# Attention and mixture of experts on one core: two shared passes inside attention's last slots, with five smaller moves

## Chip, cores, metric
One core of one Trainium2 chip runs the whole kernel as one program. The metric is the device time in microseconds; the times are medians of several runs.

## What is computed
A differential attention layer with residual and layer norm, then a top-2 mixture of 8 experts with a shared expert, residual and layer norm, over 32 sequences of 256 tokens of 128 channels. All in float32.

```python
q1, k1, q2, k2 = heads(x @ w)           # 16 heads of 8 channels
v = heads(x @ v_w)                      # 16 heads of 16 channels
att = softmax(causal(q1 k1^T / sqrt(8))) - lam * softmax(causal(q2 k2^T / sqrt(8)))
y = (att @ v), normalized per head, * (1 - LAMBDA_INIT)
x1 = layernorm(x + y @ c_w)
top_w, top_i = top_k(x1 @ gate_w + gate_b, 2); gw = softmax(top_w)
out = sum over the two experts: gw * (gelu(x1 @ w1[e] + b1[e]) @ w2[e] + b2[e])
shared = gelu(x1 @ ws1 + bs1) @ ws2 + bs2
result = layernorm(x1 + out + shared)
```

## The kernel before
The program is written engine by engine, with semaphores by hand. It has two blocks, one after the other, and the end of a block holds every engine until all are done.

**Attention** (`attention`) goes over i = 0 to B + 3 = 35 and in each i over 12 slots s. Work of several batches is interleaved: maxima of the scores of batch i, exponentials of batch i - 1 (`exponential`, L648, one per slot, from the one pair of banks `exp_pair`), attend and transposes of batches i - 1 and i - 2, the projection, norm and x1 of batches i - 3 and i - 4, and the q, k, v parts of batch i + 1. A product in near float32 is made as three float32r matmuls of high and low halves (`product3`). For q and k the halves are parts: ScalarE copies the product out of PSUM rounded (`high_part`, L605). For q TensorE then subtracts it within the bank by a matmul with minus the identity (`take_high`, L959) and ScalarE copies what is left (`low_q`, L609); for k VectorE subtracts (`low_k`, L799). SyncE spreads the parts over the stacks' rows by DMA (L417, L425). The maxima are transposed (`shift`, L1036) and copied as `shift_rows` (L621), and ScalarE itself issues the DMA that sends them into the q stack (`send_shift`, L626) one slot after.

**Routing** goes by groups of four batches: `choose` in six parts, `rank`, `share_out`, `place_records`, `name_slots` on VectorE and TensorE, then 16 indirect DMAs on GpSimd (`scatter`, L130) that put tokens into regions by expert. Seven of eight groups are routed in attention. In i = 33 to 35 no scores are left, only the rest of batches 29 to 31 and the scatters of group 6.

**The feed-forward** (`feed_forward`) makes 55 passes of 512 tokens, each of HC = 4 hidden chunks (numbered c = 4q + k): up(c) (three matmuls), Gelu (L1481), h_hi (L1484) on ScalarE, h_lo (L1602) on VectorE, down(c) (three matmuls), and for a pass turn x (L1640), x_hi, x_lo, yt (`save_y`, L1556, on VectorE), turn out (L1670) and the row (L1567 for experts, L1570 for shared passes). TensorE's order is turn_x(q + 1) at k = 0, turn_out(q - 1) at k = 1, up(c + 2), down(c). First come SH = 6 shared passes, then NB = 39 expert blocks, then the 10 other shared passes. The last routing group is handled at the head of this block: `choose` on VectorE ahead of all, `exp_gap` on ScalarE, the placing in chunk 0, and `plan_blocks` (which block belongs to which expert, and the biases by block, L1516 to L1546) in one piece in chunk 2. SyncE waits for `table_done`, blanks the ends of the regions (L1340), loads the weights of four blocks (L1321), then the rows of four blocks, then both in turn.

**Results.** GpSimd stores each block's rows by four indirect DMAs (`store_rows`, L1421). After the last one, results are loaded in 16 groups; GpSimd adds them (y_both L1433, res L1437) and computes rstd (L1446), VectorE makes the sums (L1577 to L1584) and shift (L1589), ScalarE normalizes (L1463). Chunks (q, 1) and (q, 3) from q = 48 on each carry one result group (`ended`), 14 in all; two groups come after the last pass.

## Time and profile before

| | |
|---|---|
| median of 3 runs | 1395.39 us (1394.59 to 1397.1) |
| profiled execution | 1396.14 us, its span 1394.2 us |
| TensorE busy | 1214.3 us, 87% |
| VectorE busy | 1047.4 us, 75% |
| ScalarE busy | 963.4 us, 69% |
| GpSimd busy | 902.7 us, 65% |
| chain that ended last | TensorE 15%, VectorE 8%, ScalarE 5% of the span |

Busy shares are averages over the whole span, and the stages differ; so the profile is read by stage: windows first, then the timeline where a window is empty, and the chain of waits for the rhythm of a stage. Busy time of TensorE counts pipelined matmuls up to their modelled ends.

### The profile page before, as it was taken

What the parts mean: (1) busy time and instruction counts of PE and PEld (TensorE: products, weight loads), DVE (VectorE), ACT (ScalarE), POOL (GpSimd) and SP (SyncE); (2) the same over time, 40 slices, a digit from 0 to 9 for tenths busy, and PEclk for the clock granted to TensorE, in tenths of its full rate; (3) what the DMA queues carried; (4) which work ended last, traced back from release to release, by engine and by line L of the source; (5) the groups of instructions that cost most, each with busy time, mean ns of one, the idle gap of its engine ahead of it and who ended that gap; (6) DMA issues with size and microseconds to landing.
All of it is one profiled execution on the core that took longest, in us unless ns stands there. A gap on an engine that the chain in (4) does not pass through costs nothing. (4 is left out here: it accounts for less than half of the span.)

```text
span 1394.2 us, 31271 instructions
## 1 busy us (share of the span) xinstructions
PE 1214.3 (87%) x10633; PEld 811.8 (58%) x10633; DVE 1047.4 (75%) x2377; ACT 963.4 (69%) x1516; POOL 902.7 (65%) x1447
## 2 busy tenths in 40 slices
PE   4899999999999989999999999833899999999873
PEld 3545655655555655565565565422677777777642
DVE  4678878978977977987987987424666666666897
ACT  1367777877776776777777776512688888888776
POOL 1156675688688687788778778663235555555576
PEclk9699999999999999999999998856899999999997
DMA  4222332232333233133233221013636666663453
GB/s 144 93 74 86 111 110 75 101 133 77 124 110 107 79 126 116 64 132 114 95 110 130 71 83 57 19 41 102 231 135 217 230 227 230 230 228 107 143 159 102
DMA packets 112230, 171.51 MB, mean 123 GB/s; under 512 B 13157, under 2 KB 61207, under 8 KB 106954
## 3 DMA queue, kind: packets, MB, share of 16 engines
q1 hardware_dynamic: 100554, 149.42, 31.4%
q0 software_dynamic: 9088, 16.94, 3.6%
q10 hardware_dynamic: 2432, 3.15, 0.6%
q8 instruction: 88, 1.44, 0.4%
q14 instruction: 68, 0.56, 0.1%
HBM read 78.83 MB, written 38.97 MB: 84 GB/s over the span
## 5 line engine op out<-in xcount | busy, mean ns | idle before, releaser
L815 DVE TENSOR_REDUCE maxima<-pair 128x2 f32<-128x512 f32 (+1 forms) x768 | 492.7, 683 | 132.0 <-PE pair L1023 130.7
L648 ACT ACTIVATE probs<-pair 128x1024 f32<-128x1024 f32 x384 | 392.9, 1023 | 93.2 <-PE pair L1012 89.8
L509 POOL TENSOR_SCALAR_AFFINE_SELECT probs<-probs 128x512 f32<-128x512 f32 (+1 forms) x384 | 300.9, 793 | 186.6 <-ACT probs L648 184.4
L1004 PE MATMUL pair<-k_stack,q_stack 31*128 31x256 f32 (+1 forms) x2048 | 221.3, 312 | 68.1 <-ACT probs L648 40.4
L1004 PEld LDWEIGHTS pair<-k_stack,q_stack 31*128 31x128 f32 x2048 | 152.5, 190 | 174.6 <-DVE maxima L815 120.4
L1421 POOL DMA_INDIRECT y_dram<-y_row,xin x156 | 154.4, 990 | 153.0 <-DVE y_row L1567 112.9
L1602 DVE TENSOR_TENSOR h_lo<-h,h_hi 128x512 fp32r<-128x512 f32 x220 | 165.5, 756 | 85.5 <-ACT h_hi L1484 85.5
L1012 PE MATMUL pair<-q_stack,k_stack 32*128 32x128 f32 (+1 forms) x2048 | 220.2, 313 | 3.9 <-ACT probs L648 3.8
L1063 PE MATMUL pair<-probs,v_aug 128*32 128x512 f32 (+1 forms) x2048 | 200.0, 510 | 0.0
L1023 PE MATMUL pair<-causal,ident_bf 128*128 128x256 bf16 (+1 forms) x768 | 183.9, 322 | 0.0
L632 ACT ACTIVATE y_sb<-pair 128x512 f32<-128x512 f32 x128 | 76.6, 598 | 114.4 <-PE pair L1063 114.4
L130 POOL DMA_INDIRECT xs_dram<-rec,slot_i x128 | 129.5, 1012 | 39.4 <-issue 25.1
L1012 PEld LDWEIGHTS pair<-q_stack,k_stack 32*128 32x128 f32 x2048 | 148.7, 190 | 7.9 <-ACT probs L648 4.1
L1484 ACT ACTIVATE h_hi<-h 128x512 fp32r<-128x512 f32 x220 | 139.0, 632 | 7.0
L1063 PEld LDWEIGHTS pair<-probs,v_aug 128*32 128x32 f32 x2048 | 54.6, 111 | 115.8 <-issue 102.9
L1481 ACT ACTIVATE h<-pair,bias_block 128x512 f32<-128x512 f32 x156 | 106.0, 680 | 0.1
L1455 ACT ACTIVATE x_hi<-pair 128x512 fp32r<-128x512 f32 x55 | 32.9, 598 | 84.5 <-PE pair L1640 84.5
L1074 PE MATMUL pair<-ident,y_sb 128*128 128x128 f32 x512 | 80.9, 281 | 2.1 <-ACT y_sb L632 2.0
L1631 PE MATMUL pair<-h_hi,w_block 128*128 128x512 f32 x156 | 65.9, 423 | 4.7
L1074 PEld LDWEIGHTS pair<-ident,y_sb 128*128 128x128 f32 x512 | 57.4, 143 | 21.4 <-ACT y_sb L632 10.7
L1631 PE MATMUL pair<-x_hi,w_block 128*128 128x512 f32 x156 | 68.3, 438 | 0.0
L1023 PEld LDWEIGHTS pair<-causal,ident_bf 128*128 128x128 bf16 x768 | 43.9, 98 | 37.2 <-issue 2.2
(209 smaller groups left out, 2392.7 us busy)
## 6 DMA issues: line engine op xcount, KB each, us to landing
w_block<-w_dram SPq DMA_DIRECT2D x39, 1024.0 KB, 5.0
q_stack<-part_hi SPq DMA_DIRECT2D x64, 256.0 KB, 2.7
k_stack<-part_hi SPq DMA_DIRECT2D x64, 256.0 KB, 2.9
xin<-xs_dram SPq DMA_DIRECT2D x39, 260.0 KB, 4.7
q_stack<-part_lo SPq DMA_DIRECT2D x32, 256.0 KB, 2.9
k_stack<-part_lo SPq DMA_DIRECT2D x32, 256.0 KB, 3.3
w_block<-y_dram SPq DMA_DIRECT2D x16, 512.0 KB, 4.4
w_dram<-fw_hi SPq DMA_DIRECT2D x9, 512.0 KB, 3.2
```

Source lines behind the costliest of these rows:

```text
L509: nc.gpsimd.affine_select(out=v, in_=v, compare_op=ALU.is_ge, fill=0.0, base=0, pattern=[[0, v.shape[1]], [1, P]], channel_multiplier=-1). ...
L648: nc.scalar.activation(probs[s // 6][:, s % 6].rearrange("p b q -> p (b q)"), exp_pair[:].rearrange("p b q -> p (b q)"), ACT.Exp, scale=SC ...
L815: nc.vector.reduce_max(dst, src, AX.X).then_inc(max_done, 1)
L1004: mm(max_bank[(c + b) % 3][:, a * w:(a + 1) * w], q[r, g, at:at + P], k[r, g, m * T:m * T + w], start=(a == 0), stop=False, skip_group_che ...
L1012: last = mm(exp_pair[:, b, a * w:(a + 1) * w], k[r, g, at:at + P], q[r, g, at:(m + 1) * T], start=(a == 0), stop=(a == (3 if both else 1)) ...
L1023: mm(dst, ident_bf[:], causal[:].unsqueeze(1).broadcast_to([P, dst.shape[1], P]), start=False, stop=True, skip_group_check=True).then_inc( ...
L1063: last = mm(dst, v_aug[n % 4][:, kt, 4 * g + u, :], rhs, start=(kt == 0), stop=(kt == 1))
L1074: last = nc.tensor.transpose(m_bank[:, k * P:(k + 1) * P], y_sb[g % 2][:, k * P:(k + 1) * P], ident[:])
L1421: nc.gpsimd.indirect_dma_start(y_dram[:], bass.IndirectOffsetOnAxis(ap=x[:, k, C:C + 1].bitcast(I32), axis=0), y_row[b % 2][:, k, :], None ...
L1484: nc.scalar.activation(h_hi[c % 4][:], h[c % 4][:], ACT.Copy).then_inc(hi_done, 1)
L1602: nc.vector.tensor_sub(h_lo[c % 4][:], h[c % 4][:], h_hi[c % 4][:]).then_inc(lo_done, 1)
L1631: mm(dst, a_lo, b_hi, start=first, stop=False)
```

## The change
- There is one block: `feed_forward` now returns a program for each engine as a generator, and attention's engines run it on. Its first eight steps (two shared passes, `EARLY = 2`) are taken one by one at the places `passing` of attention's last slots, and the rest after attention. Until pass 2 `down` uses one bank. To make room, buffers of both parts overlap in `late` memory.
- The last group's `choose` goes to chunks 8 to 10, its `exp_gap` to chunk 10, its rank to chunk 11, the placing to chunk 12, and `plan_blocks` is cut in pieces, one per chunk from 13 on. SyncE waits for `blocks_planned`, after the fourth piece, and no more for the biases.
- SH = 8 shared passes stand before the expert blocks, and 8 after them. Result groups go with chunks from q = 49 on: 12 in all, four after the last pass.
- k's low half is made as q's: `take_high(n, 1)` on TensorE and `low_part(n, 1)` on ScalarE, in slot 6; `low_k` is gone from VectorE.
- SyncE issues `send_shift`, in slots 1 and 8, in its own order.
- SyncE loads the weights of two blocks, the rows of two blocks, and then weights and rows in turn.
- In the shared passes after the experts ScalarE writes yt (`save_late_y`, Identity with the bias), not VectorE.

```diff
-        with ExitStack() as own:
-            attention(...)
-        feed_forward(nc, sb, sem, banks, ident, bias, route, t)
+        programs = lambda: feed_forward(nc, sb, sem, banks, ident, bias, late, route, t)
+        attention(nc, sb, sem, pairs, ident, bias, late, route, t, programs)
...
+    passing = [(B + 1, 4), (B + 1, 8), (B + 1, 10), (B + 2, 0), (B + 2, 5), (B + 2, 10), (B + 3, 0), (B + 3, 4)]
...
+            later = ffn.sync(sp)
             for i in range(B + 4):
+                if i == B:
+                    sp.wait_ge(exp_ready, 2 * SLOTS * (B - 2))
+                    sp.wait_ge(x1_stored, 16 * (B - 4))
+                    next(later)
...
+                    if s == 1 and live(i - 1):
+                        send_shift(i - 1, 1)
+                    if s == 8 and live(i):
+                        send_shift(i, 0)
...
-            def low_q(n):
-                act.wait_ge(part_left, n + 1)
-                nc.scalar.activation(part_lo[0][:], y_bank, ACT.Copy).then_inc(q_part_done, 1)
+            def low_part(n, j):
+                act.wait_ge((q_part_left, k_part_left)[j], n + 1)
+                nc.scalar.activation(part_lo[j][:], (y_bank, n_bank)[j], ACT.Copy
+                                     ).then_inc((q_part_done, k_part_done)[j], 1)
...
                     if s == 5 and live(i + 1):
                         high_part(i + 1, 1)
-                        low_q(i + 1)
+                        low_part(i + 1, 0)
+                    if s == 6 and live(i + 1):
+                        low_part(i + 1, 1)
...
+                    if (i, s) in passing:
+                        next(later)
+            for _ in later:
+                pass
...
-            def low_k(n):
-                dve.wait_ge(part_hi_done, 2 * n + 2)
-                nc.vector.tensor_sub(part_lo[1][:], n_bank, part_hi[1][:]).then_inc(k_part_done, 1)
...
-            def take_high(n):
+            def take_high(n, j):
 
-                pe.wait_ge(part_hi_done, 2 * n + 1)
-                mm(y_bank, minus_ident[:], part_hi[0][:], start=False, stop=True, skip_group_check=True
-                   ).then_inc(part_left, 1)
+                pe.wait_ge(part_hi_done, 2 * n + j + 1)
+                mm((y_bank, n_bank)[j], minus_ident[:], part_hi[j][:], start=False, stop=True, skip_group_check=True
+                   ).then_inc((q_part_left, k_part_left)[j], 1)
...
-    SH = 6
-    LATE = 3
+    SH = 8
+    EARLY = 2
+    FIRST = HC * EARLY
...
-    late = [(q, k) for q in range(SH + NB + LATE, PASSES) for k in (1, 3)]
+    late = [(q, k) for q in range(SH + NB + 2, PASSES) for k in (1, 3)]
...
+        load_block_weights(0)
+        load_block_weights(1)
+        sp.wait_ge(zero_stored, 16 * (E + 1))
+        for r in (LAST - 1, LAST):
+            route.all_sent(sp, r)
+        load_block(0)
+        load_block(1)
+        for b in range(2, NB):
+            load_block_weights(b)
+            load_block(b)
...
+        def save_late_y(q):
+
+            act.wait_ge(down_done, HC * (q + 1))
+            act.wait_ge(out_turned, q - 1)
+            nc.scalar.activation(yt[q % 2][:], down_bank(q), ACT.Identity, bias=bias[:, CH:CH + 1]
+                                 ).then_inc(late_yt_saved, 1)
...
+                if k == 0 and 1 <= q <= BEHIND:
+                    save_y(q - 1)
+                if FIRST <= c < FIRST + 3:
+                    for part in range(2):
+                        route.choose(dve, LAST, 2 * (c - FIRST) + part)
+                if c == FIRST + 4:
+                    route.share_out(dve, LAST)
+                    route.place_records(dve, LAST, rank_ps)
+                    route.name_slots(dve, LAST)
+                if c > FIRST + 4:
+                    next(plan, None)
```

## Rows read from the trace of the kernel before

**Rows 1.** Windows: length, busy of PE, PEld, DVE, ACT, POOL, clock, DMA, GB/s
```profile
900.00:920.00 20.00, 12.52 (x93) 6.81 (x91) 7.80 (x37) 6.14 (x12) 9.66 (x26) 0.76 0.07 20
920.00:940.00 20.00, 5.65 (x22) 4.16 (x22) 1.33 (x6) 3.71 (x9) 15.54 (x22) 0.50 0.16 51
...
1180.00:1200.00 20.00, 19.65 (x96) 15.15 (x95) 14.08 (x21) 16.10 (x27) 11.55 (x12) 1.00 0.65 222
...
1320.00:1340.00 20.00, 12.88 (x57) 8.71 (x57) 19.73 (x52) 15.18 (x32) 14.13 (x11) 1.00 0.54 162
```

**Rows 2.** Timeline, 912 to 960 us: start, us, engine, line, operation [idle before, releaser]
```profile
939.77 1.02 PE L1115 MATMUL pair<-gate_w,xrt 128*128 128x8 f32 x4 [0.47 <-ACT xrt L675]
...
942.98 0.96 POOL L130 DMA_INDIRECT xs_dram<-rec,slot_i  x1 [0.30 <-issue]
...
953.44 0.22 DVE L150 TENSOR_REDUCE top<-logits 128x8 f32<-128x64 f32 x1 [12.45 <-PEq L396]
```

**Rows 3.** Timeline, 956 to 980 us, the head of the feed-forward
```profile
956.37 0.23 DVE L170 TENSOR_TENSOR both<-picked 128x64 bf16<-128x64 f32 x1
956.52 1.12 PE L1640 MATMUL pair<-ident,xin 128*128 128x128 f32 x4 [15.73 <-DMA xin<-x_dram]
...
958.28 1.28 ACT L1481 ACT_TABLE_LOAD   x1
...
962.41 0.69 DVE L1602 TENSOR_TENSOR h_lo<-h,h_hi 128x512 fp32r<-128x512 f32 x1 [3.42 <-ACT h_hi L1484]
...
964.66 0.17 DVE L205 CAST slot_i<-slot 128x16 int32<-128x16 f32 x1
...
966.89 0.22 DVE L1516 CAST steps<-steps_i 128x128 f32<-128x128 int32 x1
...
978.81 1.28 DVE L1602 TENSOR_TENSOR h_lo<-h,h_hi 128x512 fp32r<-128x512 f32 x2
...
979.54 0.80 PE L1631 MATMUL pair<-h_hi,w_shared 128*128 128x512 f32 x1 [10.41 <-DVE h_lo L1602]
```

**Rows 4.** Chain of waits that ended last, in order of time: start, us, what
```profile
1161.38 0.69 ACT h L1481
...
1168.24 0.69 ACT h L1481
```

**Rows 5.** Timeline, 623 to 629 us: slots 5 to 8 of one batch in attention
```profile
623.96 0.60 ACT L609 ACTIVATE part_lo<-pair 128x512 fp32r<-128x512 f32 x1
...
624.11 0.69 DVE L799 TENSOR_TENSOR part_lo<-pair,part_hi 128x512 fp32r<-128x512 f32 x1 [0.73 <-ACT part_hi L605]
...
625.62 0.35 PE L1004 MATMUL pair<-k_stack,q_stack 31*128 31x256 f32 x1 [0.54 <-ACT probs L648]
...
626.20 1.02 ACT L648 ACTIVATE probs<-pair 128x1024 f32<-128x1024 f32 x1 [0.17 <-PE pair L1012]
...
628.47 0.55 ACTq L626 DMA_DIRECT2D q_stack<-shift_rows  x1
```

**Rows 6.** Timeline of GpSimd, 1272 to 1392 us
```profile
1288.57 0.98 POOL L1421 DMA_INDIRECT y_dram<-y_row,xin  x1 [2.00 <-DVE y_row L1567]
...
1300.16 1.29 POOL L1433 TENSOR_TENSOR y_both<-w_block 128x512 f32<-128x512 f32 x1 [6.74 <-DMA w_block<-y_dram]
...
1310.92 1.04 POOL L1446 TENSOR_TENSOR rstd<-veps,minus_half 128x4 f32<-128x4 f32 x1 [4.40 <-DVE veps L1584]
...
1381.78 1.02 POOL L1446 TENSOR_TENSOR rstd<-veps,minus_half 128x4 f32<-128x4 f32 x1 [1.50 <-DVE veps L1584]
...
1385.81 1.02 POOL L1446 TENSOR_TENSOR rstd<-veps,minus_half 128x4 f32<-128x4 f32 x1
```

**Rows 7.** Timeline of VectorE, 1315 to 1319 us, in the last passes
```profile
1315.72 0.74 DVE L1556 TENSOR_SCALAR yt<-pair,bias 128x512 f32<-128x512 f32 x1
...
1316.98 1.52 DVE L1602 TENSOR_TENSOR h_lo<-h,h_hi 128x512 fp32r<-128x512 f32 x1
1318.42 1.24 DVE L1589 SCALAR_TENSOR_TENSOR shift<-mv,rstd 128x4 f32<-128x4 f32 x1
```

More of the change, by code:

```diff
@@ L735, in _ @@
                         route.exp_gap(act, route_at(i + 1))
+                    if (i, s) in passing:
+                        next(later)
+            for _ in later:
+                pass
         @block.vector
@@ L908, in _ @@
                         nc.vector.tensor_copy(bias[:], n_bank[:, 0:CH + NE]).then_inc(bias_saved, 1)
[L909 to L911 removed]
+                    for off in (-1, 0):
+                        if (off, s) in choices and route_at(i - off) is not None:
+                            route.choose(dve, route_at(i - off), choices[off, s])
                     if s == 2 and route_at(i) is not None:
@@ L917, in _ @@
                         route.name_slots(dve, route_at(i))
+                    if (i, s) in passing:
+                        next(later)
+            for _ in later:
+                pass
         @block.tensor
@@ L1125, in _ @@
             pe.wait_ge(consts_ready, 2)
+            later = ffn.tensor(pe)
             turn_x(0)
@@ L1179, in _, with feed_forward @@
                         transpose_y(i - 1, 1)
-def feed_forward(nc, sb, sem, banks, ident, bias, route, t):
+                    if (i, s) in passing:
+                        next(later)
+            for _ in later:
+                pass
+class Programs:
+    pass
+def feed_forward(nc, sb, sem, banks, ident, bias, late, route, t):
     NE = E + 1
@@ L1200, in feed_forward @@
     w_shared = sb("w_shared", [P, 2, WC], F32R)
-    w_block = [sb(f"w_block{i}", [P, 2, WC], F32R) for i in range(WS)]
+    w_block = [late(f"w_block{i}", [P, 2, WC], 8 * i, F32R) for i in range(WS)]
     xin = [sb(f"xin{i}", [P, TT, ROW]) for i in range(XS)]
@@ L1237, in feed_forward @@
     y_sum = [sb(f"y_both{i}", [P, TT, C]) for i in range(2)]
-    res = [sb(f"res{i}", [P, TT, C]) for i in range(RING)]
+    res = [late(f"res{i}", [P, TT, C], 32 + 2 * i) for i in range(RING)]
     stats = sb("stats", [P, TT, 6])
@@ new lines, in scalar, with high_x, normalize @@
+    def scalar(act):
+        def high_x(q):
+            act.wait_ge(xt_ready, q + 1)
+            wait(act, up_ready, HC * (q - 1))
+            nc.scalar.activation(x_hi[q % 2][:], xt_bank, ACT.Copy).then_inc(xh_done, 1)
+        def save_late_y(q):
[3 more added lines that the diff above has]
+                                 ).then_inc(late_yt_saved, 1)
+        def normalize(g):
+            act.wait_ge(res_ready, g + 1)
+            if g >= 2:
+                act.wait_ge(out_stored[g % 2], 16 * (g // 2))
+            for k in range(TT):
+                last = nc.scalar.activation(out_sb[g % 2][:, k, :], res[g % RING][:, k, :], ACT.Identity,
+                                            scale=rstd[g % RING][:, k:k + 1], bias=shift[g % RING][:, k:k + 1])
+            last.then_inc(out_done, 1)
+        high_x(0)
+        for q in range(PASSES):
+            for k in range(HC):
+                c = HC * q + k
+                act.wait_ge(up_ready, c + 1)
+                wait(act, lo_done, c - 3)
@@ new lines, in scalar @@
+                if k == 0 and q > BEHIND:
+                    save_late_y(q - 1)
+                if k == 0 and q + 1 < PASSES:
+                    high_x(q + 1)
+                if c == FIRST + 2:
+                    route.exp_gap(act, LAST)
+                g = ended.get((q, k))
+                if g is not None and g >= 2:
+                    normalize(g - 2)
+                yield
+        save_late_y(PASSES - 1)
+        for g in range(max(ENDED - 2, 0), NG):
+            normalize(g)
```

725 lines of the change are left out of this document (349 added, 376 removed).

## The prediction

> **What bounds the kernel now.** I read the table of 20 us windows first [rows 1]. It shows three stages. In attention and in the expert passes TensorE is busy nearly all the time (19.65 of 20 us between 1180 and 1200); at the very end VectorE is (19.73 of 20 us between 1320 and 1340, TensorE 12.88); and between 900 and 980 nobody is: TensorE works 12.52 us of one window and 5.65 us of the next. The timeline of that hole comes second [rows 2]. Attention's last work on TensorE is the gate of batch 31 at 939.8. GpSimd's queue of scatters is done at 943.9, and the two blocks' boundary holds everybody until 953.4. Then the feed-forward starts from nothing [rows 3]: turn x at 956.5, first h_lo at 962.4, and at 966.9 VectorE begins the plan of the blocks in one piece and reaches its next h_lo at 978.8, so TensorE stands still for 10.41 us before down(3) at 979.54. From there the chain of waits repeats every 6.86 us (1161.38 to 1168.24) [rows 4]: one pass of four hidden chunks, so a chunk is 1.715 us. The last seven passes run at another rhythm, seen on GpSimd [rows 6]: rstd to rstd 5.45 us on average (1310.92 to 1381.78 in 13 steps).
>
> The sum is made against the profiled execution: span 1394.2, time 1396.14 us, which is 0.75 above the median 1395.39 of the runs.
>
> **The two shared passes in pieces, no boundary.** Eight chunks (two passes) go between attention's slots from (33, 4) on, that is from about 911 us. What they bring TensorE: 48 matmuls of 512 columns and three to five sets of transposes. The granted clock is at its lower level in that stage (0.50 between 920 and 940 [rows 1]), where such a matmul takes twice its share of a chunk; a chunk at the higher level is 1.715 us with six matmuls, so I take some 3.2 us for one in the hole, 26 us in all. TensorE is idle about 19.5 us between 911 and 941 (5 + 14.35 + 0.2, from the windows). Latencies that it can't fill: the first piece is a whole chain (transposes, x_hi, x_lo, two ups, h, h_hi, h_lo, 956.52 to 963.1 in rows 3, 6.6 us), in which TensorE stands idle about half, and later attention's own z, rstd, x1 chain of batch 31, which now starts later because project_out(31) stands behind pieces in TensorE's order; I count 8 us. So attention ends on TensorE about 941 + 26 + 8 - 19.5 = 955.5, take 956, and down(8) is next, at once. Before, down(3) came at 979.54. **Gain: 23.5 us and five chunks, 8.6 us: 32 us.** Ends: were every piece hidden, 941 (gain 47); were each of the eight pieces a serial chain of its own, some 4 us longer in half of the cases, 970 (gain 18).
>
> **The plan in pieces.** It doesn't vanish. VectorE's work for the last route is choose, 3.2 us (953.44 to 956.6), shares, places and slots, 1.7 us (963.1 to 964.8), and the plan, 12.0 us (966.9 to 978.8) [rows 2, 3]: 17 us, now spread over chunks 8 to 21. A chunk loads VectorE with 14.08/20 x 1.715 = 1.2 us at most, 1.1 as its instructions overlap at their ends, so 14 chunks leave it 14 x 0.6 = 8.4 us. The excess, 8.6 us, stands before h_lo and so before down(); TensorE's lead of up() chunks takes about 1 of it once. exp_gap in chunk 10 now stands between Gelus, so the table is loaded twice more, 2 x 1.28 us [rows 3], mostly under VectorE's own delay: 0.6. **Loss: 8.2 us**, ends 2 and 12. The expert weights and rows are asked for after chunk 16 and needed by chunks 28 to 32, some 20 us later; GpSimd's 16 scatters at 1.27 us apart take 20 us from chunk 12 on. Both fit, by about 8 us; loading in turn (two weights, two rows, and so on) has the first two blocks there sooner and costs nothing beyond.
>
> **The attention loop.** Per batch VectorE loses one 128x512 subtraction, 0.69 us; TensorE gains one matmul of 512 columns (0.24 us by its share of a chunk) and ScalarE one copy, 0.60 us [rows 5]. In slots 5 to 7 ScalarE is the crowded engine: scores(7) waited 0.54 us for its exponential. But that exponential stands ahead of the new copy, and the copy only pushes the next one, from 626.20 to at most 626.8. What follows, heads' transposes and scores(8), waited for xT_lo and the maxima, which VectorE now reaches 0.69 us earlier. So 0 in these batches; the ends are +0.5 us for each of 32 batches (most of ScalarE's 0.60 shows: 16 us) and -0.3 (VectorE was the limit where routing runs: -10 us). shift rows: ScalarE's issue of 0.55 us at 628.47 lay under an exponential, so taking it away gains 0. On SyncE it stands behind the spreads of the next batch, ahead of the loads of the expert weights and of x_res; that x_res now waits for the shift of slot 1, and has until slot 9. Its readers are six slots away: 0. SyncE's 1 MB of shared weights and six groups of x1, asked for at batch 32, lie under the last scores: 0.
>
> **The end.** The last expert row is written at 1288.5 (GpSimd's first store of it 1288.57 [rows 6]), and from it the kernel needs 105.7 us: 38 chunks with 14 of 16 results among them, two after. Now it is 30 chunks with 12 results among them, four after. The first result is on hand 14.5 us after that row (y_both 1300.16 to 1301.45, and a res that I take as somewhat longer, to 1303), but chunk (49, 1) comes 7 x 1.715 = 12.0 us after it: VectorE waits, and the first rstd comes at about +18.0, as GpSimd also has the second result to add first. Then 11 steps. They were 5.47 and 5.86 us by turns. h_lo took 1.52 us instead of 0.69 beside GpSimd's y_both, and shift 1.24 instead of 0.15: the two engines stand in each other's way, and a step is GpSimd's rstd, y_both and res followed by VectorE's shift and sums. yt (0.74 us [rows 7]) stood in every second step; without it h_lo is through before y_both, and shift isn't stuck behind res, so I take 4.5 to 5.8 by turns, 5.15: 56.7 us. Then the end as before, 12.4 us (1381.78 to 1394.2), and two more results at 4.0 us (1381.78 to 1385.81), 8.1. Sum 18.0 + 56.7 + 12.4 + 8.1 = 95.2, 10.5 less than before; but at the plain pace eight chunks fewer would be 13.7 less. **Loss: 3.2 us**, ends -1 and +7.
> By the Trainium skill, page "SBUF — State Buffer", section "Who interferes with whom", a VectorE instruction with two inputs in SBUF and a GpSimd instruction that reads SBUF exclude each other, and one with at most one such input stays outside. That speaks against moving yt, which reads PSUM: it never held GpSimd up. The 1.52 us row agrees; by that rule alone steps would stay at 5.45, which is the second rival's number.
>
> **Sum:** 1396.1 - 32.1 + 8.2 + 0 + 3.2 = 1375.4; less the 0.75, about 1375.
>
> **The rivals.**
> (A) The pieces are the delay: TensorE's, ScalarE's and VectorE's orders couple, and each of the four pieces after the first waits for an attention step that waits for a piece; attention ends at 966 to 970, and 1385 to 1389 results. For it: batch 31's chain through three engines and GpSimd's queue. Against it: the engines are over half idle there.
> (B) The end keeps its steps at 5.45, as the exclusion and not yt sets them, and sum(0) waits in full: 1375 + 11 x 0.3 + 1 = 1379.
> (C) VectorE was the limit in the batches with routing, and its 0.69 us comes back there, with the hole as forecast: 1375 - 8 = 1367, and down to 1360 if the pieces are hidden too.
> (D) Slower: ScalarE's copy of k's low half shows in full in every batch, because each exponential waits for its one pair of banks and the scores for the exponential. Its price is 0.60 us on ScalarE and 0.24 us on TensorE, 32 x 0.84 = 27 us: 1375 + 27 = 1402. It decides from 0.62 us per batch on, where 32 x 0.62 eats the 20 us. Against it: scores(7)'s exponential precedes the copy.
> (E) The change doesn't do what it says: the eight pieces run, but the stage after them is held by the last scatters, so experts start late. GpSimd is done some 8 us ahead; if that is wrong, 1383.
>
> **How the numbers follow.** Forecast 0.37 (1370 to 1381 with its own bounds), A 0.15, B 0.14, C 0.20, D 0.08, of which 0.05 ends above 1398.2 and 0.03 costs half of it, E 0.06. The range 1360 to 1392 leaves out D and a little of C. A measurement of this kernel can tell 0.2%, 2.8 us: faster (below 1392.6) 0.91, same 0.04, slower 0.05.
>
> **What would show it.** Right: no 9.5 us hole before the feed-forward; TensorE's 10.41 us wait at L1602 gone and in its place waits of some 0.6 us at each of 14 chunks; down(8) near 956; batches still 26 us apart; steps of 4.5 and 5.8 us between GpSimd's rstd; four results after the last pass. Wrong: batches at 26.5 us or more (D), or 25.5 (C); steps all 5.45 (B); gate(31) after 965 (A); a wait of TensorE for xin or w_block at the first expert block (E).

## The result and the profile after

The changed kernel takes 1358.95 us (median of 4 runs, 1356.97 to 1363.23), the kernel before beside it 1394.99 us (1394.33 to 1397.1): ratio 0.9746, interval 0.9727 to 0.9764. That is 36 us saved where 20 were forecast, and 1 us below the range. Span of the profiled execution: 1356.9 us.

The page of the changed kernel: busy time, then TensorE's and VectorE's tenths and the granted clock in 40 slices of 34 us.
```profile
span 1356.9 us, 31330 instructions
...
PE 1216.4 (90%) x10665; PEld 813.6 (60%) x10665; DVE 1015.0 (75%) x2337; ACT 979.9 (72%) x1558; POOL 897.7 (66%) x1447
...
PE   5899999999999999999999999886899999999872
...
DVE  4678778978977977887887887534866667666696
...
PEclk9799999999999999999999999778999999999996
```
TensorE's busy time is what it was (1214.3 before) in a span 37 us shorter, so what went is idle time. VectorE has 32 us less work, ScalarE 17 more.

Windows of the changed kernel, the counterpart of [rows 1]: the hole, the expert passes, the end.
```profile
900.00:920.00 20.00, 15.56 (x59) 11.49 (x57) 6.70 (x19) 9.04 (x16) 10.39 (x24) 0.74 0.09 27
920.00:940.00 20.00, 12.73 (x44) 9.01 (x45) 5.65 (x13) 8.35 (x16) 11.24 (x18) 0.74 0.13 42
940.00:960.00 20.00, 15.61 (x79) 10.60 (x78) 15.31 (x49) 15.65 (x25) 8.06 (x16) 1.00 0.19 58
960.00:980.00 20.00, 15.77 (x70) 10.69 (x69) 18.41 (x37) 11.09 (x18) 12.76 (x13) 1.00 0.59 195
980.00:1000.00 20.00, 19.64 (x95) 15.26 (x94) 13.59 (x20) 16.63 (x27) 0.00 (x0) 1.00 0.62 223
...
1300.00:1320.00 20.00, 14.77 (x67) 10.38 (x66) 19.73 (x53) 18.47 (x38) 16.43 (x13) 1.00 0.54 158
```
TensorE works 12.7 us of the emptiest window instead of 5.65, and from 980 on it is full. Between 960 and 980 VectorE is busy 18.41 us: that is the plan.

The timeline of the changed kernel around the hole, for [rows 2, 3]: start, us, engine, line, operation [idle before, releaser].
```profile
899.67 0.63 PE L1707 MATMUL pair<-ident,xin 128*128 128x128 f32 x4
...
923.49 0.50 PE L1698 MATMUL pair<-x_hi,w_shared 128*128 128x512 f32 x1 [3.80 <-ACT h L1538]
...
941.46 0.61 PE L1147 MATMUL pair<-gate_w,xrt 128*128 128x8 f32 x4 [0.47 <-ACT xrt L705]
...
942.22 0.96 POOL L130 DMA_INDIRECT xs_dram<-rec,slot_i  x1 [0.30 <-issue]
...
944.25 0.21 DVE L150 TENSOR_REDUCE top<-logits 128x8 f32<-128x64 f32 x1
...
944.39 0.50 PE L1698 MATMUL pair<-h_hi,w_shared 128*128 128x512 f32 x1 [1.09 <-DVE yt L1620]
...
966.20 0.50 PE L1698 MATMUL pair<-h_hi,w_shared 128*128 128x512 f32 x1 [1.01 <-DVE h_lo L1667]
...
975.64 0.50 PE L1698 MATMUL pair<-h_hi,w_shared 128*128 128x512 f32 x1 [0.97 <-DVE h_lo L1667]
```
The first piece starts at 899.7 and TensorE still waits between pieces, for 3.80 us at 923.5; attention's last gate is at 941.5, and the 9th chunk's first down matmul (down(8)) follows 3 us later. The single wait of 10.41 us in [rows 3] is replaced by nine waits of 0.4 to 1.1 us for h_lo between 948 and 978, 6.6 us in all.

GpSimd's timeline of the changed kernel, for [rows 6]: the first store of the last expert row, the first sum, and rstd of the results.
```profile
1265.73 0.98 POOL L1473 DMA_INDIRECT y_dram<-y_row,xin  x1 [2.01 <-DVE y_row L1631]
...
1276.52 1.29 POOL L1485 TENSOR_TENSOR y_both<-w_block 128x512 f32<-128x512 f32 x1 [5.95 <-DMA w_block<-y_dram]
...
1282.21 1.04 POOL L1498 TENSOR_TENSOR rstd<-veps,minus_half 128x4 f32<-128x4 f32 x1
...
1302.55 1.02 POOL L1498 TENSOR_TENSOR rstd<-veps,minus_half 128x4 f32<-128x4 f32 x1
1303.54 1.29 POOL L1485 TENSOR_TENSOR y_both<-w_block 128x512 f32<-128x512 f32 x1
1304.91 1.62 POOL L1489 TENSOR_TENSOR res<-racc,y_both 128x512 f32<-128x512 f32 x1
1308.04 1.40 POOL L1498 TENSOR_TENSOR rstd<-veps,minus_half 128x4 f32<-128x4 f32 x1 [1.50 <-DVE veps L1648]
1309.41 1.50 POOL L1485 TENSOR_TENSOR y_both<-w_block 128x512 f32<-128x512 f32 x1
1310.99 1.31 POOL L1489 TENSOR_TENSOR res<-racc,y_both 128x512 f32<-128x512 f32 x1
1312.41 1.02 POOL L1498 TENSOR_TENSOR rstd<-veps,minus_half 128x4 f32<-128x4 f32 x1
...
1337.34 1.02 POOL L1498 TENSOR_TENSOR rstd<-veps,minus_half 128x4 f32<-128x4 f32 x1 [1.50 <-DVE veps L1648]
```
The steps are 5.49 and 4.37 us by turns. Only the longer one waits for VectorE (1.50 us for veps); the shorter has no wait at all. Five of the eleven steps are of the shorter kind.

**Anchors.** To say in which stage a time arises, I read the same five points in every profile (us): the copy of x1 of batch 0 and of batch 28 (ScalarE, L670 before, L700 after), the start of TensorE's last gate, and the first store of the last expert row, then the span. Batch 28 is the 29th, counted from 0; the expectations below call the same copy that of batch 29.

| kernel | batch 0 | batch 28 | last gate | last row | span |
|---|---|---|---|---|---|
| before | 152.30 | 897.61 | 939.77 | 1288.57 | 1394.2 |
| after | 148.24 | 886.60 | 941.46 | 1265.73 | 1356.9 |
| after once more (g4_again) | 150.62 | 892.54 | 947.57 | 1271.83 | 1363.2 |
| k's half undone (f1_noklow) | 152.88 | 904.77 | 957.67 | 1281.97 | 1373.1 |
| the same again (h3_noklow2) | 152.37 | 899.16 | 954.04 | 1278.54 | 1368.5 |
| no pieces (f4_nopieces) | 149.83 | 889.83 | 931.07 | 1274.68 | 1364.5 |
| plan whole (g2_plan_whole) | 149.60 | 889.39 | 943.96 | 1275.58 | 1366.5 |
| loads not in turn (g3_loads) | 149.36 | 889.37 | 942.33 | 1271.14 | 1362.6 |
| yt on VectorE (g1_yt_dve) | 150.28 | 888.69 | 943.55 | 1267.80 | 1364.5 |

The profile of after is 11.0 us ahead at batch 28. The forecast had 0 there.

### The profile page after: what moved, and what is told of

Its sections match the earlier page's. It is cut to its first block, busy times and chain, and to the rows that moved or that the text cites. A ratio compares the mean times of both kernels' runs of the same rounds, so it can differ in the third digit from the quotient of the medians.

```text
span 1356.9 us, 31330 instructions
## 1 busy us (share of the span) xinstructions
PE 1216.4 (90%) x10665; PEld 813.6 (60%) x10665; DVE 1015.0 (75%) x2337; ACT 979.9 (72%) x1558; POOL 897.7 (66%) x1447
## 4 chain that ended last, share of the span: by engine, by line
PE 56%; ACT 14%; issue 10%; POOL 10%; DVE 9%; DMA 1%; SPq 0%; ACTq 0%; POOLq 0%; DVEq 0%
PE pair L1095 12%; PE pair L1036 8%; PE pair L1055 7%; PE pair L1698 5%; PE pair L1044 4%; PE pair L1700 4%; PE pair L1699 4%; ACT probs_late L678 3%; PE pair L1106 3%; DVE h_lo L1667 3%; DVE maxima L845 3%; ACT h L1538 2%; ACT h_hi L1541 2%; PE pair L1129 2%; POOL res L1489 2%
## 5 line engine op out<-in xcount | busy, mean ns | idle before, releaser
L543 POOL TENSOR_SCALAR_AFFINE_SELECT probs_early<-probs_early 128x512 f32<-128x512 f32 (+1 forms) x192 | 151.5, 794 | 127.8 <-ACT probs_early L678 126.7
L678 ACT ACTIVATE probs_early<-pair 128x1024 f32<-128x1024 f32 x192 | 195.8, 1020 | 50.4 <-PE pair L1044 48.7
L1667 DVE TENSOR_TENSOR h_lo<-h,h_hi 128x512 fp32r<-128x512 f32 x220 | 157.7, 720 | 93.2 <-ACT h_hi L1541 93.1
L678 ACT ACTIVATE probs_late<-pair 128x1024 f32<-128x1024 f32 x192 | 198.1, 1032 | 30.0 <-PE pair L1044 29.2
L543 POOL TENSOR_SCALAR_AFFINE_SELECT probs_late<-probs_late 128x512 f32<-128x512 f32 (+1 forms) x192 | 149.7, 789 | 54.3 <-ACT probs_late L678 52.9
L1095 PE MATMUL pair<-probs_early,v_aug 128*32 128x512 f32 (+1 forms) x1024 | 100.7, 513 | 0.0
L1095 PE MATMUL pair<-probs_late,v_aug 128*32 128x512 f32 (+1 forms) x1024 | 95.8, 492 | 0.0
```

The costliest lines, as they stand in the source:

```text
L543: nc.gpsimd.affine_select(out=v, in_=v, compare_op=ALU.is_ge, fill=0.0, base=0, pattern=[[0, v.shape[1]], [1, P]], channel_multiplier=-1). ...
L678: nc.scalar.activation(probs[s // 6][:, s % 6].rearrange("p b q -> p (b q)"), exp_pair[:].rearrange("p b q -> p (b q)"), ACT.Exp, scale=SC ...
L1095: last = mm(dst, v_aug[n % 4][:, kt, 4 * g + u, :], rhs, start=(kt == 0), stop=(kt == 1))
L1667: nc.vector.tensor_sub(h_lo[c % 4][:], h[c % 4][:], h_hi[c % 4][:]).then_inc(lo_done, 1)
```

## The experiments

**k's low half and the shift rows, each alone on the kernel before.** e1_klow makes k's low half as the change does; e2_shift moves `send_shift` to SyncE; e3_both does both.

```diff
 e1_klow, on the kernel before
-                nc.vector.tensor_sub(part_lo[1][:], n_bank, part_hi[1][:]).then_inc(k_part_done, 1)
+                mm(n_bank, minus_ident[:], part_hi[1][:], ...)            # TensorE, slot 6
+                nc.scalar.activation(part_lo[1][:], n_bank, ACT.Copy)     # ScalarE, slot 6
 e2_shift, on the kernel before
-                act.dma_start(q_stack[...], shift_rows[o][:])             # ScalarE, slots 2 and 8
+                sp.dma_start(q_stack[...], shift_rows[o][:])              # SyncE, slots 1 and 8
```


> The kernel before with k's low half alone made by TensorE and ScalarE. The changed kernel reached the x1 copy of batch 29 some 11.0 us earlier than the kernel before (886.60 against 897.61 us), 4.1 of it before the first copy and 7.0 in the batches between. Theory V (VectorE was the limit in the batches with routing and shared the delay of every clock dip; its 0.69 us per batch comes back): 6 to 8 us faster than before, in the batches between. Theory S (the gain is the shift rows' issue leaving ScalarE): within 1.5 us of before. The recorded forecast for this edit was 0.

> The kernel before with the shift rows' DMA alone issued by SyncE. Theory V: within 1 us of before in the batches, as the 0.55 us issue lay under an exponential; at most 3 us at the start, where ScalarE's issue of the first shift rows took 1.12 us and the first exponential stood behind it. Theory S: 7 to 11 us faster.

> The kernel before with both edits. Both theories: 10 to 12 us faster than before, if nothing else of the change works in attention; under 8 would say that another edit (the buffers' places, the loads) has a part.

Measured, beside 1394.33 us: e1 1385.99 us, ratio 0.9945 (0.9923 to 0.9966); e2 1395.24, 1.0007 (0.9992 to 1.0022); e3 1385.79, 0.9934 (0.9915 to 0.9954). So k's low half alone gives 8 us, the shift rows nothing, and together they give what the first gives, 8.5 us, less than the 10 to 12 expected. The trace of e1 has batch 0 at 149.81 and batch 28 at 889.58: 2.5 us at the start and 5.5 us in the batches.

Where in the batches: the groups of TensorE's instructions between 160 and 880 us, before, e1 and after: line, operation x count | busy, mean ns | idle time before them and by whom it was ended.
```profile
L1004 PE MATMUL pair<-k_stack,q_stack 31*128 31x256 f32 (+1 forms) x1722 | 181.6, 306 | 44.7 <-ACT probs L648 32.4 <-DVE maxima L815 9.2
```
```profile
L1002 PE MATMUL pair<-k_stack,q_stack 31*128 31x256 f32 (+1 forms) x1716 | 180.1, 305 | 37.9 <-ACT probs L650 29.4 <-DVE maxima L816 4.8 <-issue 0.3
```
```profile
L1036 PE MATMUL pair<-k_stack,q_stack 31*128 31x256 f32 (+1 forms) x1716 | 180.3, 305 | 37.1 <-ACT probs_late L678 18.5 <-ACT probs_early L678 9.9 <-DVE maxima L845 4.8
```
The scores wait about 7 us less in both kernels that have the new low half, 4.4 of it for VectorE's maxima and the rest for the exponentials.

**Seven shared passes first instead of eight** (e4_sh7: `SH = 7`).


> The changed kernel with 7 shared passes ahead of the experts and 9 after, so 14 results go with chunks and 2 after. A result after the last pass costs 3.75 us (rstd to rstd), a pass with two results 9.85, a plain pass 6.86: 9.85 - 2 x 3.75 - 6.86 = -4.5 us. The blocks' rows are asked for behind the last scatter at about 978 us and land near 984, while pass 7's rows would be wanted at about 982: 2 us lost. Expected 2.5 us faster than the changed kernel (1356.5 against 1359); if the load is later than that, equal or slower.

Expected 2.5 us faster than the change, it is 4 us slower: 1363.18 us (1361.25 to 1364.54; 0.9775, 0.9753 to 0.9797). From the copy of batch 28 (889.56) to the end its profile takes 471.3 us, the change's 470.3 and 470.7, so the gain is absent, and about 1 us of the loss is this edit's. TensorE comes to the first expert block before its rows do:
```profile
988.40 1.12 PE L1707 MATMUL pair<-ident,xin 128*128 128x128 f32 x4 [5.56 <-DMA xin<-xs_dram]
```

**k's low half undone in the changed kernel** (f1_noklow: `low_k` back on VectorE, `take_high(n, 1)` and `low_part(n, 1)` out).


> The changed kernel with k's low half again by VectorE's 128x512 subtraction; its one added matmul and ScalarE copy per batch are gone, everything else stays. Theory V (attention was bound by VectorE in part, and k's low half moved off it is where the attention loop's 7 us and part of the start's 4.1 came from): x1 copy of batch 29 at 893 to 896 us instead of 886.6 and the whole about 8 us longer, 1367. Theory N (the term was rightly 0 and the earlier copies are the clock's and the other layout's doing): 1359, within 3 us.

1372.91 us (1370.73 to 1374.87; 0.9841, 0.9820 to 0.9861), 14 us slower than the change, against about 8 expected. The difference is all ahead of the last gate (16.2 us in the table; from there to the last row both take 324.3). To see where, I took the lengths of batches 1 to 28 (copy to copy). All but a few are 25.7 to 27.2 us; the others are 27.6 to 31. In every long batch of before, e1, the change, f1 and h3 TensorE's granted clock falls for 3 to 14 us to its lower level. Windows of 2 us in batch 9 of f1 (28.0 us long):
```profile
380.00:382.00 2.00, 1.34 (x14) 0.90 (x14) 1.93 (x8) 2.00 (x5) 0.74 (x2) 1.00 0.77 249
382.00:384.00 2.00, 1.61 (x18) 1.21 (x19) 2.00 (x5) 1.73 (x4) 1.15 (x3) 1.00 1.01 379
384.00:386.00 2.00, 2.00 (x22) 1.07 (x24) 1.37 (x4) 1.45 (x2) 1.49 (x7) 0.71 0.93 318
386.00:388.00 2.00, 2.00 (x16) 0.40 (x8) 0.74 (x2) 0.17 (x1) 1.50 (x7) 0.50 0.78 243
```
and about the same place of the changed kernel (26.2 us long):
```profile
376.00:378.00 2.00, 1.61 (x18) 1.14 (x17) 1.83 (x4) 2.00 (x5) 0.80 (x2) 1.00 0.93 346
378.00:380.00 2.00, 1.91 (x23) 1.28 (x22) 1.62 (x4) 1.70 (x4) 1.50 (x7) 1.00 1.00 384
380.00:382.00 2.00, 2.00 (x30) 0.91 (x28) 1.29 (x2) 1.27 (x2) 1.51 (x7) 1.00 0.75 237
```
In f1 TensorE is busy 2.95 of 4 us up to 384, and then the clock goes from 1.00 to 0.50 (2.4 to 1.2 GHz); in the change 3.52 of 4, and it stays. But this doesn't show that the idle time brought the fall. A second profile of f1's program (h3_noklow2, below) is busy 2.92 of 4 us at the same place, and the clock stays up:
```profile
379.40:383.40 4.00, 2.92 (x32) 2.08 (x33) 3.93 (x11) 3.76 (x8) 1.90 (x4) 1.00 0.88 312
383.40:385.40 2.00, 2.00 (x26) 1.15 (x29) 1.54 (x5) 1.48 (x2) 1.46 (x7) 1.00 0.85 309
```
The extra idle time in f1 is the scores' wait for maxima that stand behind `low_k`:
```profile
380.74 0.68 DVE L896 TENSOR_TENSOR part_lo<-pair,part_hi 128x512 fp32r<-128x512 f32 x1
...
381.34 1.28 DVE L840 TENSOR_REDUCE maxima<-pair 128x2 f32<-128x512 f32 x2
...
382.08 0.38 PE L1038 MATMUL pair<-k_stack,q_stack 31*128 31x256 f32 x1 [0.58 <-DVE maxima L840]
```
The batches by kind, in us (plain: mean of batches 1 to 4; routing: mean of 5 and 17; long: how many of the 28 take over 27.3):

| kernel | plain | routing | long |
|---|---|---|---|
| before | 25.92 | 26.49 | 3 |
| e1_klow | 25.97 | 26.21 | 3 |
| after | 25.97 | 26.19 | 2 |
| g4_again | 25.96 | 26.23 | 3 |
| f1_noklow | 25.91 | 26.48 | 7 |
| h3_noklow2 | 25.92 | 26.50 | 3 |
| h1_knarrow | 25.71 | 26.11 | 4 |
| h2_fill | 25.93 | 26.48 | 3 |
| i1_names7 | 25.97 | 26.75 | 4 |
| i2_names6 | 25.96 | 26.77 | 6 |

**The same move with VectorE copying** (f2_kdve, on the kernel before: TensorE takes the high half away, VectorE copies what is left).
```diff
-                dve.wait_ge(part_hi_done, 2 * n + 2)
-                nc.vector.tensor_sub(part_lo[1][:], n_bank, part_hi[1][:]).then_inc(k_part_done, 1)
+                dve.wait_ge(k_part_left, n + 1)
+                nc.vector.tensor_copy(part_lo[1][:], n_bank).then_inc(k_part_done, 1)
```


> The kernel before; TensorE takes k's high half away by a matmul as in the change, but VectorE still does the copy of what is left (one input instead of two), in the same slot. Theory V (the gain comes from VectorE's relief): VectorE's work is nearly unchanged, some 0.60 instead of 0.69 us per batch, and now it also waits for TensorE: 1394, within 2 us. Theory P (the gain comes from TensorE's side, its extra matmul keeping the granted clock up, or from the order of the banks): 1386 to 1388, as with the whole move.

Neither: 1421.62 us (1413.68 to 1432.11; 1.0197, 1.0134 to 1.0260), 27 us slower than before. Batches 2 and 4 take 26.65 us, and 12 of 28 are over 27.3. `low_k` now waits for TensorE, and every maximum queued on VectorE waits with it. VectorE's waits between 160 and 880 us (who waited for whom: us in total, times, longest):
```profile
DVE part_lo L800 <- PE pair L960: 28.7, 26, 2.4
```
In the kernel before they are 11.3 us, for ScalarE's part_hi. The copy itself is no shorter than the subtraction: 0.69 us, where 0.60 was expected. The run says what such a wait costs, and nothing on theory V or P.

**x's low half treated like k's** (f3_xlow, on the changed kernel: a matmul of 256 columns and a ScalarE copy in slot 7 in place of VectorE's xT_lo). The low half of x that it makes isn't the same numbers as before; work and order are as meant.


> The changed kernel with x's low half treated as k's was: TensorE subtracts xT_hi from the transposes by one matmul of 256 columns and ScalarE copies the rest (128x256), so that VectorE loses one more 128x256 subtraction with PSUM input per batch. Theory V: VectorE is still near its limit in the routing batches, another 2 to 5 us come off: 1354 to 1357. Rival: with k's half gone VectorE is no longer the limit, and ScalarE's extra copy stands in slot 7 ahead of the shift rows and heads that TensorE waits for: 1359 to 1368.

1381.64 us (1378.90 to 1384.45; 0.9915, 0.9893 to 0.9937), 22 us slower than the change, more than the rival had. Plain batches take 26.69 us instead of 25.97, and 22 of the 28 pay 0.56 us or more. In the four plain batches the scores wait for the exponentials as long as in the change (2.7 and 2.1 us), so this isn't the chain that rival D named. What is new is a wait of TensorE's transposes of the heads for ScalarE's copy:
```profile
PE pair L1123 <- ACT xT_lo L645: 1.3, 4, 0.3
```
That is 0.3 of the 0.7 us in a batch, and the added matmul some more; the rest I didn't find. Moving a subtraction off VectorE helps only where nobody stands waiting for it on the new engine.

**No pieces among the slots** (f4_nopieces: the three `if (i, s) in passing: next(later)` taken out, all eight chunks run after attention in the same block).


> The changed kernel with its eight feed-forward chunks all after attention's last slot instead of among the last slots; one block, no boundary, no second load. The prediction priced the hole, pieces and boundary together at 32 us (18 to 47). My theory: gate(31) then ends 13 us earlier, at about 929, but chunk 0 starts a whole chain after it (6.6 us) and the eight chunks take 8 x 1.715 = 13.7 us and VectorE's choose and share (5 us) stand ahead of the first ones: down(8) at about 950 to 956 instead of 944.4, so 1364 to 1370. Rival: without the boundary TensorE goes on at once and the pieces were worth almost nothing, since they delayed gate(31) by as much: 1359 to 1362.

1365.79 us (1364.55 to 1366.34; 0.9792, 0.9772 to 0.9812), in the range of my theory. Its last gate stands 41.2 us after batch 28's copy, about as before (42.2) and not 54.9, and the feed-forward's first transposes follow at once:
```profile
931.07 1.02 PE L1143 MATMUL pair<-gate_w,xrt 128*128 128x8 f32 x4 [0.47 <-ACT xrt L705]
931.94 1.09 PE L1701 MATMUL pair<-ident,xin 128*128 128x128 f32 x4
```
Before, these two were 16.75 us apart (939.77 and 956.52 [rows 2, 3]). From batch 28's copy to the last row f4 takes 384.9 us, the change 379.1 to 379.3 in three profiles (after, g4, g1), before 391.0 with eight chunks fewer in it (389.3 to 390.5 in e1, e2 and e3, whose program is the same there). So with eight chunks (13.7 us) on equal terms the whole is worth 25.6 us, or 24 to 25 by the other three: 5.7 of them from putting pieces among the slots, 19.8 from all the rest. f4's end from the last row on is 1.4 us shorter (89.8 us instead of 91.2), but so it is in h1 and h3, which have the pieces (89.2 and 89.9).

The rest is one block without a boundary, the plan in pieces and the loads in turn, and no run undoes the boundary alone. As an estimate: g2 and g3 below lose 7.3 and 2.6 us by the last row when the plan and the loads are undone singly. If these add up, some 10 us are left for the boundary, which had held everybody for 9.5 us (943.9 to 953.4 [rows 2]).

**yt, plan and loads, each undone in the changed kernel; and the changed kernel once more.**
```diff
 g1_yt_dve
-                if k == 0 and 1 <= q <= BEHIND:
+                if k == 0 and q >= 1:                    # VectorE's save_y for all passes
-                if k == 0 and q > BEHIND:                # ScalarE's save_late_y
 g2_plan_whole
-                if c > FIRST + 4:
-                    next(plan, None)
+                if c == FIRST + 5:
+                    for _ in plan: pass
 g3_loads
+        (weights of blocks 0 to 3, then rows of blocks 0 to 3, then in turn)
```


> The changed kernel with the copy of the down product's tail (yt, 128x512) again by VectorE in the last eight passes instead of ScalarE; nothing else differs. Theory Y (yt is what made GpSimd's steps 5.45 us on average before): steps between GpSimd's rstd are 5.4 to 5.5 again instead of 5.01, 11 steps, so 4 to 6 us longer: 1363 to 1365. Rival B of the prediction (VectorE's and GpSimd's mutual exclusion sets the steps, yt lies outside it): 1359, within 1 us.

> The changed kernel with the plan of the expert blocks in one piece in chunk 13 instead of spread over chunks 13 to 21. Theory C1 (VectorE is the limit in that stage, so spreading only moves its excess): one wait of TensorE of 8 to 10 us and none of the many of 0.4 to 1.0; the whole within 3 us of 1359. Theory C2 (the pieces lie in VectorE's spare time, which one block can't use): first y store of the last expert row some 5 us later, 1363 to 1366.

> The changed kernel with the first four weight loads of the expert blocks issued ahead of the first four row loads, as before, instead of in turn. Prediction: costs nothing, 1359 within 1.5 us. Rival: the weights' 1 MB lie ahead of the rows of the first expert block, and TensorE waits for xin or x_hi at chunk 32 by 1 to 6 us, as it did by 5.56 with one shared pass less ahead of it.

> The changed kernel itself once more, for what two profiled executions of one program differ by: the start (first exponential 49.0 in its first profile, 50.5 in the profile of the kernel whose first 900 us are the same) and the batches in which the granted clock falls (two of 28 there, three in the other). Theory: both vary by chance, up to 1.5 us at the start and 1.9 us for a fall, so 3 of the 11 us at batch 29 may be chance; batches without a fall agree within 0.1 us. Rival: they are fixed by the program, and the second profile has the same start and the same two falls.

g1: 1366.39 us (1365.84 to 1368.59; 0.9783, 0.9744 to 0.9822). Against the change once more in the same set (1360.30, 1360.04 to 1364.96; 0.9735, 0.9697 to 0.9772) that is 6.1 us. Its eleven steps take 60.7 us instead of 55.1, mostly 5.47 and 5.87 by turns, and ten of the eleven wait 1.50 us for veps:
```profile
1306.91 1.02 POOL L1497 TENSOR_TENSOR rstd<-veps,minus_half 128x4 f32<-128x4 f32 x1 [1.51 <-DVE veps L1644]
...
1312.37 1.40 POOL L1497 TENSOR_TENSOR rstd<-veps,minus_half 128x4 f32<-128x4 f32 x1 [1.50 <-DVE veps L1644]
```
Theory Y holds, 1 us above its range, and rival B falls.

g2: 1367.69 us (1366.67 to 1369.36; 0.9788, 0.9749 to 0.9827), 7.4 us. From the last gate to the last row it takes 331.6 us instead of 324.3, and TensorE's wait is one:
```profile
971.65 0.79 PE L1699 MATMUL pair<-h_hi,w_shared 128*128 128x512 f32 x1 [11.56 <-DVE h_lo L1667]
```
So C1 falls, and C2 had the sign and less than the size (7.3 us at the last row where 5 were expected): the pieces hide 7.3 us of the plan.

g3: 1363.36 us (1361.95 to 1364.36; 0.9754, 0.9715 to 0.9792), 3.1 us by the medians, though the two ranges of times overlap. What decides is the trace: from batch 28's copy to the last row it takes 381.8 us instead of 379.1 to 379.3, and the rival's wait is there:
```profile
991.08 1.12 PE L1707 MATMUL pair<-ident,xin 128*128 128x128 f32 x4 [3.16 <-DMA xin<-xs_dram]
```
g4, the same program: its second profile has other starts (first exponential 51.1 instead of 49.0) and a third long batch (23), and ends 6.3 us later. Plain and routing batches agree within 0.05 us. So of a single profile about 3 to 6 us at batch 28 are chance: the seven profiles of kernels whose first 880 us are the change's have batch 28 between 886.60 and 892.54, median 889.39. That is 8.2 us ahead of before, as e1 has (8.0).

**VectorE's time or TensorE's work?** Three kernels and a repetition, all with k's low half on VectorE except the last.
```diff
 h1_knarrow, on f1_noklow
+                r = slice(0, 2 * T if n == 0 else 64)
+                nc.vector.tensor_sub(part_lo[1][:, r], n_bank[:, r], part_hi[1][:, r])
 h2_fill on f1_noklow, h4_afill on the changed kernel, in project(n, 1)
+                        last = mm(dst[:, m * T:(m + 1) * T], w_lo[:, 2 * j + m, :], xT_lo[:], ...)
```
In h1 the subtraction takes 0.22 us instead of 0.69. The filler of h2 and h4 stands in slot 5, one slot ahead of the matmul that the change added.


> The changed kernel with k's low half by VectorE again (as f1_noklow), but the subtraction covers only 64 of the 512 columns from the second batch on, so that part of k's low half is left out (stale); no work is given to TensorE or ScalarE for it. Theory V (what k's low half costs on VectorE is VectorE's time, 0.69 us in front of the maxima that the shift rows wait for): as fast as the changed kernel or faster, 1356 to 1362, with two or three falls of the granted clock in batches 1 to 28 instead of seven. Theory P (TensorE's own extra matmul keeps its clock up): as slow as f1_noklow, 1370 to 1375, seven falls.

> The changed kernel with k's low half by VectorE again (as f1_noklow), and TensorE given more work in the same slot: the product of the two low halves of k's projection, 512 columns in two matmuls, as much as the matmul that the change added. Theory V: 1372 to 1376, as slow as f1_noklow or slower by the work, six or more falls of the clock. Theory P: 1359 to 1363, two or three falls.

> The program of f1_noklow once more, for what of its 14 us is chance. If the falls of the granted clock are set by the program: again six to eight in batches 1 to 28 and 1371 to 1375. If they were chance: three to five, as in the kernel before whose loop is nearly the same, and 1365 to 1369.

> The changed kernel plus the same filler as in h2_fill: the two low halves of k's projection multiplied as well, 512 more columns on TensorE per batch. Theory P and any theory in which more matmuls keep the clock up: the falls at batches 14 and 27 go, 1354 to 1357, which would beat both kernels. Theory V: the work costs up to 0.24 us per batch where TensorE is the limit, 1359 to 1367.

h1: 1362.30 us (1361.10 to 1364.70; 0.9773, 0.9751 to 0.9794). h2: 1369.10 (1367.47 to 1369.26; 0.9812, 0.9792 to 0.9832). h3: 1370.08 (1367.38 to 1370.71; 0.9817, 0.9795 to 0.9839). h4: 1362.79 (1361.51 to 1364.66; 0.9767, 0.9748 to 0.9787). Taking two thirds of the time off VectorE and giving it to nobody brings 7.8 us (h1 beside h3, whose ranges lie apart). The change itself isn't in this set; in g4's set it took 1360.30 us, 9.8 us less than h3, or 11.4 by the ratios to the kernel before. More matmuls bring nothing (h2 beside h3), and h4 is 2.5 us above g4, with intervals that overlap.

Theory V stands and P falls, but V's numbers were not all met. h2 is 3 us below V's range, h1 has four long batches, not two or three, and h3 has three long batches where f1 has seven, and still 1370. So the count of f1 was partly chance, the time wasn't. Averaged over both pairs (f1 and after, h3 and g4) the undone half costs 11.9 us in the changed kernel and brought 8.3 in the one before.

Two things come with k's half on VectorE in every such profile. The copy of batch 0 is at 152.3 to 153.0 us in before, e2, f1, h2 and h3, and at 148.2 to 150.6 in e1, e3 and the seven profiles of the change's attention. And batch 14 takes 30.9 or 31.0 us in before, e2, f1 and h3, against 29.2 to 30.1 in those nine. Batch 26 is long (28.8 us) in e2, f1 and h3, which have k's half on VectorE and the shift rows on SyncE, and in neither profile of the change nor before; that would be 3 us of the difference. In h2 it isn't long, so this stays open.

**Is VectorE's place ahead of the maxima still worth something?** `name_slots` (1.0 us of VectorE in a routing batch) from slot 5 to slot 7 (i1_names7) or 6 (i2_names6).
```diff
-                    if s == 5 and route_at(i) is not None:
+                    if s == 7 and route_at(i) is not None:
                         route.name_slots(dve, route_at(i))
```


> The changed kernel with name_slots (four VectorE instructions, 1.0 us, in each of the seven routing batches of attention that carry it) in slot 7 behind the maxima instead of in slot 5, where the maxima of slot 6 wait for it. Theory V (VectorE's time ahead of the maxima of slots 6 and 7 is what counts): 0.3 to 0.8 us less in each such batch, and perhaps a fall of the clock less: 1353 to 1358, faster than both kernels. Rival: the maxima's lateness is made up by slot 8 anyway, and slot_i is later for GpSimd: 1359 to 1361.

> The same with name_slots in slot 6, behind the maxima of slot 6 and the variance and ahead of xT_lo and the maxima of slot 7. Theory V: it then stands in front of xT_lo, for which TensorE's transposes wait, so little or nothing comes off: 1357 to 1362. Rival: only the maxima of slot 6 matter, and it is as good as slot 7, under 1357.

Both are slower than the change: 1364.79 us (1363.85 to 1367.02; 0.9786, 0.9769 to 0.9803) and 1364.24 (1362.31 to 1368.91; 0.9776, 0.9760 to 0.9793). In i1 the routing batches take 26.75 us instead of 26.19. The maxima of slot 6 are early now, but the logits stand behind `name_slots`, and TensorE needs their bank for the next attend:
```profile
381.25 1.50 PE L1095 MATMUL pair<-probs_early,v_aug 128*32 128x512 f32 x16 [0.41 <-DVE logits L894]
```
i2 has the same length of routing batches (26.77 us) and six long batches. So V as I had put it, with slots 6 and 7 singled out, falls: neither of the two later places is free in the routing batches, while work taken off VectorE altogether helps (h1). None of the kernels tried beats the change.

## Why the prediction was wrong, and where it was right

Time by stage, forecast against the change. For the attention part I take the median of the seven profiles, since one profile differs by up to 6 us.

| term | forecast | measured | from |
|---|---|---|---|
| attention loop and its start | 0 | -8 | anchors; e1_klow 1385.99 |
| batch 28 to last row, on equal chunks | -23.9 (32.1 less 8.2) | -25.6 | anchors |
| last row to the end | 95.2 | 91.2 | anchors |

The three misses are 8 + 1.7 + 4.0 = 13.7 us of the 16; the rest is within what two executions differ by. In the profiled execution itself attention is 11.0 us ahead, and 11.0 + 1.7 + 4.0 is the whole miss.

**The step that failed is "So 0 in these batches": the attention loop's term, put at 0, measured -8.** I priced k's low half from one stretch in which the scores wait for the exponential and the copy falls behind it [rows 5]. For plain batches that was right: 25.92 us before and 25.97 with the move. h1 shows why it is a tie, since with an eighth of the subtraction and no work for anybody else they take 25.71, so either engine's way costs 0.2 to 0.3. But VectorE also stands ahead of the maxima in the batches that carry routing, in the start and in the long batches. Of e1's 8.0 us at batch 28, 2.5 lie ahead of batch 0's copy, 2.7 in the three long batches, 1.6 in the six routing batches, and 1.2 in the others, most of it in the two behind the long batch 14. The start and the long batches weren't in the working at all, and I didn't follow the start further.

Rival C had 8 us and a chance of 0.20. Its direction and its engine were right: it is VectorE's time. Its price came right by luck. It placed all of the 8 us in the routing batches, and these give 1.6 us (26.49 to 26.21 each, not the 0.69 that it counted on); the batches of 25.5 us that were to be its sign appear nowhere. The range ended at C's best case (1360) and had no room for the smaller gains at the end and in the hole beside it.

**The hole** went as forecast. The pieces push the last gate by 13 us (54.9 after batch 28's copy, 42.2 before; forecast 15), down(8) was due at 956 less the 11 us that attention is ahead, 945, and came at 944.4. What the prediction didn't separate is that the boundary, the plan and the loads together carry most: 19.8 us, the pieces 5.7 (f4). Rivals A and E fall: attention's last gate is at 941.5 and not behind 965, GpSimd's last scatter starts at 975.5, and TensorE doesn't wait for expert rows.

**The plan.** Forecast a loss of 8.2 us; from down(8) to the last row are 321.3 us for 182 chunks, 312.1 at 1.715, so 9.2. The waits for h_lo were forecast as some 0.6 us at each of 14 chunks; they are nine of 0.4 to 1.1. g2 shows what it would be in one piece: 7.3 more.

**Loads in turn, forecast 0:** right as a sum, since nobody waits for them in the change; but it isn't nothing. Issued as before they cost 3.1 us (g3), and with one pass less ahead 5.56 us of waiting for the same rows (e4). The prediction's "both fit, by about 8 us" was too wide: a pass of 6.86 us less leaves 5.56 us of waiting, so the margin is some 1.3 us.

**The shift rows, forecast 0:** right, 1.0007 (e2).

**The end.** Steps were forecast at 4.5 and 5.8 by turns, 5.15 on average; they are 4.37 and 5.48, 5.01 over eleven: 1.5 us. The first rstd comes 16.5 us after the last row, not 18.0; from the last of these steps to the end are 19.6 us, not 20.5. The reason given for the gain, yt, holds (g1: 5.6 us in the steps). The Trainium skill, page "SBUF — State Buffer", section "Who interferes with whom", puts yt outside the exclusion of VectorE and GpSimd, as it reads only one input from SBUF, and rival B drew from it that steps stay at 5.45. The traces don't speak against that rule: yt takes its 0.74 us and delays nobody on GpSimd (before's rstd at 1381.78 runs beside it in its 1.02 us [rows 6]). But taken off VectorE's queue it lets the next sums come in time for five of the eleven rstd, and the conclusion "outside the exclusion, so no gain" was false.

**D** fell for k (plain batches 0.05 us longer). For x in f3 its price came true (0.7 us in a plain batch), but not its chain: the scores' waits for the exponentials are unchanged.

## What to carry to other kernels

Price an edit in an interleaved loop for each kind of iteration, not for the one at hand: list the iterations' lengths first, and read the waits of the longest kind. Moving work from a crowded engine to another pays where the first has no free place, and costs more than it saves where another engine's queue has to wait for the copy (f3). A wait put at the head of a crowded engine's queue costs far more than the work itself (f2). If two rivals of one sign are independent, the range has to hold their sum.

## What the runs showed of the hardware

One program's profiles differ in how often TensorE's granted clock falls in attention: two long batches of 28 with a fall in after and three in g4_again, seven in f1 and three in h3. Such a batch takes 1.5 to 4 us more than it does otherwise. Not every fall costs time: every profile has one in batch 28, which isn't long. Nor is every long batch one with a fall: batch 14 of h1 takes 28.1 us without one. Ahead of the fall shown TensorE had been idle for 1.05 of 4 us; at the same place of h3 it was idle for 1.08 of 4 us, and none came.

On VectorE a copy of 128x512 out of PSUM takes as long as the subtraction that reads PSUM and SBUF: both 0.69 us (f2, f1).

VectorE and GpSimd go on holding each other up in the end stage, as in [rows 7]. VectorE's timeline of the changed kernel:
```profile
1309.08 0.68 DVE L1667 TENSOR_TENSOR h_lo<-h,h_hi 128x512 fp32r<-128x512 f32 x1
1309.67 1.26 DVE L1653 SCALAR_TENSOR_TENSOR shift<-mv,rstd 128x4 f32<-128x4 f32 x1
...
1312.84 2.39 DVE L1667 TENSOR_TENSOR h_lo<-h,h_hi 128x512 fp32r<-128x512 f32 x2
```
A shift of 128x4 beside y_both (1309.41) takes 1.26 us, and two h_lo 2.39 instead of 1.28 [rows 3]. What the change took out is only yt between them.
